# Alternating PSUM pairs, early table requests and half-width projections in a two-attention, two-FFN kernel

## The diff under test

Five things are changed. The gate and up banks of FFN blocks alternate between banks 0, 1 and banks 2, 3 in the order in which PE makes the blocks (0,0), (1,0), (0,1), (1,1), (2,0), ..., but for the first two. The query, key and value projections of sequence 1 in attention A are made for 256 tokens at a time, as those of sequence 0 were. The transposes of the first four tiles of the FFN's layer norm use two banks in turn in place of one. ACT gets a small activation of a function ahead of its first real use: Silu ahead of each FFN and Exp ahead of attention B. The first gate and up products of the second FFN are listed in two halves of two terms each, and the lists of all engines are put in another order in places.

```diff
             if n == 1 and t < TB:
-                return bank[5]
+                return bank[1 if t % 2 else 5]
...
+        def gu_bank(i, b, j):
+
+            first = isinstance(i, int) and (i == 0 or (i, b) == (1, 0))
+            return bank[2 * (b if first else 1 - b) + j]
...
+            def table(silu_next):
+
+                act.activation(idle[:], mhalf[:, :, 0], ACT.Silu if silu_next else ACT.Exp)
...
         PE_A = [
-            ("warm", 0, 4), ("warm", 0, 4), ("warm", 0, 16), ("ln", 0, 0), ("ln", 0, 1), ("ln", 0, 2),
-            ("warm", 0, 4), ("warm", 0, 4), ("ln", 0, 3), ("qkv", 0, 0), ("qkv", 0, 1), ("qkv", 0, 2),
+            ("warm", 0, 4), ("warm", 0, 16), ("ln", 0, 0), ("warm", 0, 4), ("ln", 0, 1), ("warm", 0, 4),
+            ("ln", 0, 2), ("warm", 0, 4), ("ln", 0, 3), ("qkv", 0, 0), ("qkv", 0, 1), ("qkv", 0, 2),
...
-            ("y", 0, 0), ("y", 0, 1), ("y", 0, 2), ("y", 0, 3), ("t", 1, 0), ("t", 1, 1), ("pv", 1, 0),
-            ("ln", 1, 0), ("t", 1, 2), ("pv", 1, 1), ("t", 1, 3), ("ln", 1, 1), ("ln", 1, 2), ("pv", 1, 2),
...
+            ("pv", 0, 3), ("s", 1, 2), ("s", 1, 3), ("y", 0, 0), ("y", 0, 1), ("y", 0, 2), ("t", 1, 0),
+            ("t", 1, 1), ("y", 0, 3), ("pv", 1, 0), ("ln", 1, 0), ("ln", 1, 1), ("t", 1, 2), ("pv", 1, 1),
...
         ACT_FIRST = [
-            ("ln", 0, ("c", 2, 6)), ("ln", 0, ("c", 2, 7)), ("q_out", 0, 0), ("q_out", 0, 1), ("k", 0, 0),
-            ("vT", 0, 0), ("v", 0, 0), ("q_out", 0, 2),
+            ("table", 0, 0), ("ln", 0, ("c", 2, 6)), ("ln", 0, ("c", 2, 7)), ("q_out", 0, 0), ("q_out", 0, 1),
+            ("k", 0, 0), ("vT", 0, 0), ("v", 0, 0), ("q_out", 0, 2),
...
         DVE_ZERO = [
-            ("scale", 0, (0, 0)), ("s", 0, (0, 0)), ("scale", 0, (0, 1)), ("q_out", 0, 3), ("s", 0, (0, 1)),
+            ("q_out", 0, 3), ("scale", 0, (0, 0)), ("s", 0, (0, 0)), ("scale", 0, (0, 1)), ("s", 0, (0, 1)),
...
                 elif what == "qkv":
-                    part = slice(0, SEQ)
+                    half, t = divmod(t, 3)
+                    pe.wait_ge(ln_lo, TB * b + 2 * half + 2)
+                    pe.wait_ge(lo_done, t + 1)
                     if b:
-                        pe.wait_ge(ln_lo, NT)
                         pe.wait_ge(*((a_lo, t + 1) if t < 2 else (a_vt, 1)))
-                    else:
...
+                    part = slice(2 * P * half, 2 * P * half + 2 * P)
+                    cols = slice(SEQ * b + 2 * P * half, SEQ * b + 2 * P * half + 2 * P)
...
-                        if isinstance(i, int) and i == 1:
-                            if b == 0:
-                                continue
-                            pe.wait_ge(f_zd, done)
-                        else:
-                            pe.wait_ge(f_zd, done - 1)
+                        if isinstance(i, int) and i == 1 and b == 0:
+                            continue
+                        pe.wait_ge(f_zd, done - 1)
                         for j in range(2):
-                            gate_up(b, j, i, par, bank[2 * b + j][:], (f_gate, f_up)[j])
+                            gate_up(b, j, i, par, gu_bank(i, b, j)[:], (f_gate, f_up)[j])
```

More of the change, by code:

```diff
@@ L102, in build @@
         mhalf = sb("mhalf", [P, TB, 1])
+        idle = sb("idle", [P, TB])
         small_end = place[0]
@@ L119, in build @@
         ao_lo = sb("ao_lo", [P, NB, SEQ], F32R)
-        idle = sb("idle", [P, TB])
         a_bias = sb("a_bias", [P, 3])
@@ L378, in build @@
         POOL_FIRST = [
-            ("ln", 0, ("a", 2, 7)), ("q", 0, (0, 1)), ("q", 0, (1, 1)), ("q_out", 0, 0), ("q_out", 0, 1),
-            ("k_rot", 0, 0), ("q", 0, (2, 1)), ("q_out", 0, 2), ("q", 0, (3, 1)),
+            ("ln", 0, ("a", 2, 7)), ("q", 0, (0, 1)), ("q", 0, (1, 1)), ("q_out", 0, 0), ("k_rot", 0, 0),
+            ("q_out", 0, 1), ("q", 0, (2, 1)), ("q_out", 0, 2), ("q", 0, (3, 1)),
         ]
         ACT_FIRST = [
-            ("ln", 0, ("c", 2, 6)), ("ln", 0, ("c", 2, 7)), ("q_out", 0, 0), ("q_out", 0, 1), ("k", 0, 0),
-            ("vT", 0, 0), ("v", 0, 0), ("q_out", 0, 2),
+            ("table", 0, 0), ("ln", 0, ("c", 2, 6)), ("ln", 0, ("c", 2, 7)), ("q_out", 0, 0), ("q_out", 0, 1),
+            ("k", 0, 0), ("vT", 0, 0), ("v", 0, 0), ("q_out", 0, 2),
         ]
@@ L421, in build @@
             ("t", 0, (1, 0)), ("s", 0, (2, 1)), ("t", 0, (1, 1)), ("w", 0, 9), ("s", 0, (2, 2)),
-            ("norm", 0, (2, 1)), ("norm", 0, (2, 2)), ("w", 2, 0), ("q_out", 1, 0), ("s", 0, (2, 3)),
+            ("norm", 0, (2, 1)), ("norm", 0, (2, 2)), ("q_out", 1, 0), ("s", 0, (2, 3)), ("w", 2, 0),
             ("pv", 0, (1, 1)), ("norm", 0, (2, 3)), ("s", 0, (3, 0)), ("q_out", 1, 1), ("norm", 0, (3, 0)),
@@ L469, in build @@
             ("s", 0, (1, 3)), ("norm", 0, (1, 2)), ("norm", 0, (1, 3)), ("norm", 0, (2, 0)), ("s", 0, (2, 0)),
[2 rows of a table removed]
+            ("ln", 0, ("c", 3, 2)), ("t", 0, (1, 0)), ("t", 0, (1, 1)), ("s", 0, (2, 1)), ("s", 0, (2, 2)),
+            ("norm", 0, (2, 1)), ("norm", 0, (2, 2)), ("norm", 0, (2, 3)), ("pv", 0, (1, 1)), ("s", 0, (2, 3)),
             ("ln", 0, ("c", 3, 3)), ("s", 0, (3, 0)), ("s", 0, (3, 1)), ("norm", 0, (3, 0)), ("gu", 0, 1),
@@ L557, in build @@
         PE_A = [
-            ("warm", 0, 4), ("warm", 0, 4), ("warm", 0, 16), ("ln", 0, 0), ("ln", 0, 1), ("ln", 0, 2),
-            ("warm", 0, 4), ("warm", 0, 4), ("ln", 0, 3), ("qkv", 0, 0), ("qkv", 0, 1), ("qkv", 0, 2),
+            ("warm", 0, 4), ("warm", 0, 16), ("ln", 0, 0), ("warm", 0, 4), ("ln", 0, 1), ("warm", 0, 4),
+            ("ln", 0, 2), ("warm", 0, 4), ("ln", 0, 3), ("qkv", 0, 0), ("qkv", 0, 1), ("qkv", 0, 2),
             ("qkv", 0, 3), ("ln", 0, 4), ("qkv", 0, 4), ("qkv", 0, 5), ("ln", 0, 5), ("s", 0, 0), ("s", 0, 1),
[8 rows of a table removed]
+            ("s", 0, 2), ("ln", 0, 6), ("v", 0, 0), ("s", 0, 3), ("ln", 0, 7), ("qkv", 1, 0), ("qkv", 1, 1),
+            ("qkv", 1, 2), ("qkv", 1, 3), ("qkv", 1, 4), ("t", 0, 0), ("qkv", 1, 5), ("t", 0, 1), ("s", 1, 0),
[6 rows of a table added]
         ]
@@ L573, in build @@
             ("pow", 0, 0), ("pow", 0, 1), ("pow", 0, 2), ("pow", 0, 3), ("aw", 0, 0), ("aw", 0, 1),
-            ("aw", 0, 2), ("pow", 0, 4), ("bo", 0, 0), ("bo", 0, 1), ("pow", 0, 5), ("pow", 0, 6), ("bo", 0, 2),
-            ("pow", 0, 7), ("aw", 0, 3), ("bo", 0, 3), ("bo", 0, 4), ("gu", 0, 0), ("bo", 0, 5), ("bo", 0, 6),
+            ("aw", 0, 2), ("bo", 0, 0), ("pow", 0, 4), ("bo", 0, 1), ("pow", 0, 5), ("pow", 0, 6), ("bo", 0, 2),
+            ("pow", 0, 7), ("bo", 0, 3), ("aw", 0, 3), ("bo", 0, 4), ("bo", 0, 5), ("gu", 0, 0), ("bo", 0, 6),
             ("pow", 1, 0), ("bo", 0, 7), ("pow", 1, 1), ("pow", 1, 2), ("gu", 0, 1), ("pow", 1, 3),
@@ L581, in build @@
         ACT_A = [
[9 rows of a table removed]
[9 rows of a table added]
         ]
         DVE_A = [
-            ("bn", 0, 0), ("var", 0, 0), ("bn", 0, 1), ("center", 0, 0), ("bn", 0, 2), ("var", 0, 1),
+            ("bn", 0, 0), ("var", 0, 0), ("bn", 0, 1), ("bn", 0, 2), ("center", 0, 0), ("var", 0, 1),
             ("var", 0, 2), ("bn", 0, 3), ("var", 0, 3), ("center", 0, 1), ("center", 0, 2), ("ln", 0, 0),
[6 rows of a table removed]
[6 rows of a table added]
             ("t", 0, 2), ("t", 0, 3), ("rec", 1, 1), ("s", 1, 2), ("s", 1, 3), ("o", 0, 0), ("rec", 1, 2),
             ("v", 1, 0), ("rec", 1, 3), ("y", 0, 0), ("y", 0, 1), ("bn", 1, 0), ("bn", 1, 1), ("var", 1, 0),
[4 rows of a table removed]
-            ("center", 1, 4), ("var", 1, 5), ("y", 1, 3), ("var", 1, 6), ("bn", 1, 7), ("var", 1, 7),
-            ("center", 1, 5), ("ln", 1, 4), ("center", 1, 6), ("z", 0, 0), ("center", 1, 7), ("ln", 1, 5),
-            ("ln", 1, 6), ("ln", 1, 7),
[7 rows of a table added]
         ]
@@ L765, in run_a @@
                     act.wait_ge(f_gate, 1)
-                    silu(0, 0)
+                    silu(0, 0, 0)
+                elif what == "table":
+                    table(t)
                 elif what == "qk":
@@ L794, in run_a, with silu @@
                     act.activation(ao_hi[:, b, :], a_pv_bank(b)[:], ACT.Copy).then_inc(a_oh, 1)
-            def silu(slot, b):
-                act.activation(f_sil[:, slot, :], bank[2 * b][:], ACT.Silu, scale=1.0 / 128.0)\
+            def silu(slot, i, b):
+                act.activation(f_sil[:, slot, :], gu_bank(i, b, 0)[:], ACT.Silu, scale=1.0 / 128.0)\
                    .then_inc(f_silu, 1)
@@ L807, in ffn, with block @@
             def ffn(n):
-                def block(p, slot, b, ups=None, weights=None):
+                def block(p, slot, i, b, ups=None, weights=None):
                     done = NB * NI * n + p
@@ L811, in block @@
                         act.wait_ge(f_gate, done + 1)
-                        silu(slot, b)
+                        silu(slot, i, b)
                     if weights is not None:
@@ L822, in chunk @@
                 def chunk(i, par, last=False):
-                    block(NB * i, 0, 0, NB * i, None if last else (i + 1, 1 - par))
```

(72 more changed lines are left out.)

## The computation

```python
x = x + attn_a(layernorm(x), Wqkv, bqkv, Wo, bo)  # one head of 128, no mask
x = x + ffn(layernorm(x), w_gate, w_up, w_down)   # 512 -> 1376 -> 512
x = x + attn_b(layernorm(x), wq, wk, wv, wo)      # 32 heads, 8 KV heads, rope, causal
x = x + ffn(layernorm(x), w_gate, w_up, w_down)

def ffn(x):
    xf = x / 128.0
    inter = silu(xf @ w_gate.T) * (xf @ w_up.T)
    inter_q = trunc(clip(inter * 128.0, -128.0, 127.0))      # int8
    return trunc(clip((inter_q @ w_down.T) * 128.0, -128.0, 127.0))
```

## The kernel as it stood

| what | before |
|---|---|
| time, median of 3 | 1167.38 us (1167.37 to 1168.48) |
| profiled execution: its own time, its span | 1168.56 us, 1166.6 us |
| PE busy | 1142.9 us, 98% of the span |
| PE weight loads, DVE, ACT, POOL busy | 82%, 73%, 57%, 39% |
| PE's share of the chain that ended last | 90% |
| PE idle, 460 to 940 us (middle of attention B) | 0.0 us |
| PE idle, 0 to 60 us (60.0 less 16.48 less 34.20) | 9.3 us |
| start to start, 256-column matmuls of attention A (from 13.06 us) | 0.12 us |
| start to start, 512-column matmuls of attention A (from 28.76 us) | 0.23 us |
| PE's idle time that ended with f_z (DVE) | two waits of 0.95 us, ended at 85.20 and 1017.12 us |

### One profiled run, no edit

How to read it: one execution, slowest core, us unless ns; L and a number is a source line. 1 busy time by engine, 2 the same in 40 slices (tenths; PEclk the granted TensorE clock), 3 DMA queues, 4 the chain that set the end, 5 groups by cost and what they waited for, 6 DMA issues and landing times.

```text
span 1166.6 us, 18746 instructions
## 1 busy us (share of the span) xinstructions
PE 1142.9 (98%) x5682; PEld 951.6 (82%) x5682; DVE 847.2 (73%) x1998; ACT 660.8 (57%) x1493; POOL 453.8 (39%) x378
## 2 busy tenths in 40 slices
PE   8899999989999999999999999999999999999998
PEld 7678888768888888888888888888888887788886
DVE  7687766987767677677777776767777787767755
ACT  4644342337666766665756765766666677444421
POOL 4424443554333433432632532343343251244422
PEclk9999999999999999999999999999999999999999
DMA  5102211101101100110200110110110010022101
GB/s 176 46 28 82 67 57 39 46 10 46 37 11 37 46 10 18 45 27 0 63 27 0 45 36 9 36 45 9 36 36 18 10 55 1 28 82 80 36 19 55
DMA packets 24665, 45.22 MB, mean 39 GB/s; under 512 B 2864, under 2 KB 3120, under 8 KB 24624
## 3 DMA queue, kind: packets, MB, share of 16 engines
q1 hardware_dynamic: 23760, 43.40, 12.2%
q10 hardware_dynamic: 864, 1.31, 0.3%
HBM read 42.60 MB, written 2.10 MB: 38 GB/s over the span
## 4 chain that ended last, share of the span: by engine, by line
PE 90%; DVE 6%; issue 1%; POOL 1%; ACT 1%; DMA 0%; POOLq 0%; DVEq 0%; ACTq 0%
PE bank L1214 18%; PE bank L1216 18%; PE bank L1215 18%; PE bank L1222 16%; PE bank L1225 8%; PE bank L1466 6%; PE bank L1371 2%; PE bank L1370 2%; DVE xn_tmp L956 1%; PE bank L1235 1%; DVE stats L950 1%; PE bank L1442 1%; DVE xn_lo L962 1%; POOL rstd L638 1%; DVE f_off L1025 1%
## 5 line engine op out<-in xcount | busy, mean ns | idle before, releaser
L899 ACT ACTIVATE prob<-prob,nmax 128x128 f32<-128x128 f32 (+3 forms) x256 | 142.7, 557 | 65.9 <-DVE nmax L1174 65.7
L697 POOL TENSOR_TENSOR rq_cos<-rq_cos,rq_sin 128x512 f32<-128x512 f32 x64 | 82.7, 1293 | 202.7 <-DVE rq_sin L1153 202.6
L650 POOL TENSOR_TENSOR f_val<-f_val,f_sgn 128x512 f32<-128x512 f32 x59 | 76.3, 1294 | 183.5 <-DVE f_val L1030 183.5
L846 ACT ACTIVATE prob<-prob,rec 128x128 f32<-128x128 f32 (+3 forms) x256 | 137.4, 553 | 4.3 <-DVE rec L1198 4.2
L1214 PE MATMUL bank<-xn_hi,wgu_lo 128*128 128x512 f32 x352 | 137.6, 391 | 1.9 <-DVE f_z L1013 1.9
L1182 DVE TENSOR_TENSOR pt_lo<-bank,pt_hi 128x512 fp32r<-128x512 f32 x160 | 109.9, 688 | 40.7 <-ACT pt_hi L908 39.8
L908 ACT ACTIVATE pt_hi<-bank 128x512 fp32r<-128x512 f32 x160 | 94.4, 590 | 79.0 <-PE bank L1466 78.9
L1216 PE MATMUL bank<-xn_hi,wgu_hi 128*128 128x512 f32 x352 | 137.1, 389 | 0.0
L1215 PE MATMUL bank<-xn_lo,wgu_hi 128*128 128x512 f32 x352 | 137.0, 389 | 0.0
L1214 PE MATMUL bank<-xn_hi,wq_lo 128*128 128x512 f32 x256 | 105.1, 411 | 0.8 <-DVE xn_lo L962 0.8
L1174 DVE CUSTOM_DVE_ANT_0 prob<-bank,tab_m 128x256 f32<-128x256 f32 (+2 forms) x192 | 104.6, 545 | 0.3 <-issue 0.3
(11 more groups left out here) (147 smaller groups left out, 2938.5 us busy)
## 6 DMA issues: line engine op xcount, KB each, us to landing
raw<-weights SPq DMA_DIRECT2D x149, 256.0 KB, 2.7
out<-x SPq DMA_DIRECT2D x7, 256.0 KB, 2.0
x<-x ACTq DMA_DIRECT2D x4, 256.0 KB, 5.6
x<-x SPq DMA_DIRECT2D x4, 256.0 KB, 5.5
tab_q<-rope SPq DMA_DIRECT2D x1, 512.0 KB, 3.9
tab_m<-masks SPq DMA_DIRECT2D x1, 384.0 KB, 4.4
raw<-weights ACTq DMA_DIRECT2D x1, 256.0 KB, 6.0
a_bo<-bo SPq DMA_DIRECT2D x1, 256.0 KB, 7.7
```

The source lines that it names most:

```text
L697: pool.tensor_tensor(rq_cos[:, h % 2, :], rq_cos[:, h % 2, :], rq_sin[:, h % 2, :], ALU.add).then_inc(q_sum, 1)
L846: act.activation(prob[k % 2][:, h, 0:w], prob[k % 2][:, h, 0:w], ACT.Copy, scale=rec[:, k, h:h + 1]).then_inc(norm_done, 1)
L899: act.activation(prob[k % 2][:, h, 0:w], prob[k % 2][:, h, 0:w], ACT.Exp, bias=nmax[:, k, h:h + 1], scale=-1.0, accum_out=esum[:, k, h:h + ...
```

## On the chip

Run time went down by 0.52%.

| | before | after |
|---|---|---|
| time, median | 1167.38 us (1167.01 to 1168.48) | 1161.16 us (1160.98 to 1161.52) |
| ratio | | 0.9948, 95% interval 0.9935 to 0.996 |
| profiled execution: time, span | 1168.56 us, 1166.6 us | 1161.52 us, 1159.7 us |
| PE busy | 1142.9 us | 1138.6 us |

The kernel became 6.2 us faster; 7.1 us were forecast. Its rows add up to 6.9 us, which is more than the medians' 6.2 us, because the profiled execution of the kernel before is one of its longer ones, 1.2 us above its median.

What follows compares the result with a forecast made beforehand. TensorE was taken to bound the kernel, busy for 1142.9 of 1166.6 us. Terms of 0.5 + 3 + 1.9 + 2.5, about 8 us, less 0.9 us for new waits, gave 1160.3 us, range 1157 to 1164.2 us.

Steps and rivals of the forecast that it cites:

- Projections by 256 tokens: Sequence 1's projections in attention A: most of a 0.98 us wait goes, more matmuls cost about 0.4 us; together 0.5 us won.
- Border of attention A to the first FFN: Around the FFN's first transposes: some 2 us of PE idle time and 1 us of slow clock won back, 3 us.
- two banks and the earlier normalization: At the FFN's first transposes, where PE idles 1.64 and 1.46 us with one bank: should give back some 2 us.
- Waits for f_z: Block (1,1) of each FFN: with alternating pairs of banks the 0.95 us wait goes, once in each FFN, 1.9 us.
- The Exp request and the slow stretch behind the wait: Ahead of attention B's first softmax: 1.28 us table load leaves the chain, 1.7 us clock loss mostly goes; 2.5 us together.
- The 0.9 us taken off for new waits: Taken off the summed gain of about 8 us for new waits that the rearranged lists may open.

## Looking back

### Why the prediction was near in its sum and wrong in one step

**The main cause.** The gain of 6.2 us is two things. The alternating gate and up banks, put alone into the kernel before, took it from 1167.13 to 1164.2 us (2.9 us): TensorE (PE) no longer waits 0.95 us, once in each FFN, until DVE has read the banks that the next block overwrites. Attention A's part alone (the lists, a second bank for the transposes, projections by 256 tokens) took it to 1163.56 us (3.6 us). Both together took 1161.26 us, against 1161.16 us for the whole change. The rest of the change (the table requests, the halved gate and up products, the rearranged lists of attention B) gives 0.35 us and takes back 0.4 us elsewhere.

**Projections by 256 tokens: forecast 0.5 us, 0.8 us measured** between the same instructions of both traces. The wait of 0.98 us for the last of four tiles went, and 72 matmuls at 0.12 us cost little more than 36 at 0.23 us.

**Border of attention A to the first FFN: forecast 3 us, 2.7 us measured.** Here PE idled 1.64 and 1.46 us for transposes, and the granted clock fell to half behind the first wait. The forecast put 2 us on the idle time and 1 us on the clock. That both belong to it was shown from the other side: the changed kernel with one transpose bank again took 3.3 us more (1164.46 us), with a wait of 2.06 us and the clock at 0.54 for 3.5 us behind it. How much of it is idle time and how much the clock, no run separates. Bank and lists need each other: the bank alone in the kernel before gave 0.9 us, and the lists with one bank made this part 0.62 us longer than before (18.38 us against 17.76 us). The forecast of "two banks and the earlier normalization" named both, rightly.

**Waits for f_z: forecast 1.9 us, 2.5 us measured** with the banks alone (1.21 us in the first FFN, 1.28 us at the second). The mechanism held; the size was short, as a wait of 0.95 us also stretches the matmul before it and the start of the one behind. In the whole change only 2.1 us of it arrive, because the rearranged last unit opens a wait of 1.34 us for a transpose in place of one of 0.69 us.

**The Exp request and the slow stretch behind the wait: forecast 2.5 us, some 0.4 us measured.** This is the step that failed. The prediction had the table load of 1.28 us leave the chain ahead of the second pair of scores, and most of the 1.7 us that the low clock was taken to cost behind that wait go with a shorter wait. Between the two traces, 0.57 us were won up to that pair and 0.16 us lost behind it. The table load did leave the chain (it starts at 230.47 us in the changed kernel), and in the profiled execution the stretch did run at the full clock. But the wait fell from 1.85 to 1.31 us, by 0.54 us and not by 1.28, and the 1.7 us of clock did not arrive at all. Without the request the changed kernel took 1161.91 us (0.75 us more, with overlapping ranges), and with none of attention B's changes 1161.26 us. The load was also not quite inside the wait: it ran from 257.98 to 259.26 us and the wait from 258.54 to 260.39 us.

In place of what was won, GpSimd (POOL) now held DVE up. These are the changed kernel's timelines of POOL and then of DVE:

```profile
252.62 1.26 POOL L709 TENSOR_TENSOR qT_lo<-rq_cos,qT_hi 128x512 fp32r<-128x512 f32 x1 [0.74 <-ACT qT_hi L903]
257.32 1.29 POOL L698 TENSOR_TENSOR xn_tmp<-xn_tmp 128x512 f32<-128x512 f32 x1 [3.44 <-DVE xn_tmp L1139]
```

```profile
253.10 0.92 DVE L1188 CUSTOM_DVE_ANT_0 prob<-prob,tab_m 128x128 f32<-128x128 f32 x1
...
254.75 0.28 DVE L1188 CUSTOM_DVE_ANT_0 prob<-prob,tab_m 128x128 f32<-128x128 f32 x1
...
257.35 1.41 DVE L1188 CUSTOM_DVE_ANT_0 prob<-prob,tab_m 128x128 f32<-128x128 f32 x1
```

One and the same DVE instruction on 128x128 takes 0.28 us when POOL is idle, and where it is held up it ends only after POOL's instruction, which began first: at 253.96 us behind one that ended at 253.88, and at 258.70 us behind one that ended at 258.61 (the maximum is read out at those times). The Trainium skill says this in "SBUF — State Buffer", section "SBUF: two separate sides": a DVE instruction with two SBUF inputs and a GpSimd instruction that reads SBUF share a port pair as an exclusive lock, and the one that starts first keeps it for its whole length. This trace agrees, with 0.92 and 1.41 us against 0.28. So with the softmax 1.3 us earlier, the first of these instructions ran into POOL's low part of q (qT_lo), which it had missed by coming late, and 0.64 us of the 1.28 were gone. The last one held up the row maximum and with it PE for 0.52 us. That it was held up is not new. DVE's timeline of the kernel before has, under the slow stretch:

```profile
263.56 1.39 DVE L1174 CUSTOM_DVE_ANT_0 prob<-prob,tab_m 128x128 f32<-128x128 f32 x1
```

That the clock gave nothing back is read from two instructions that all traces have, the first matmul of the second pair of scores of attention B and a product with pt_lo (the low part of the transposed probabilities) some 690 us later:

| kernel | slow stretch there | DVE held up for 1.4 us | time between, us |
|---|---|---|---|
| before with alternating banks alone | no | no | 690.64 |
| before with the second bank alone | no | no | 690.76 |
| changed, without the Exp request | yes | no | 691.75 |
| changed, with one transpose bank | yes | no | 691.71 |
| before, with both of the change's main parts | yes | no | 691.67 |
| changed | no | yes | 691.84 |
| before | yes | yes | 691.68 |
| before with attention A's part alone | yes | yes | 691.78 |

Either costs about 1.0 to 1.2 us and both together cost no more than one, as losses on parallel paths do. The difference arises at once: the same matmul, forty behind the first of the pair, starts 8.28 us after it with the banks alone (neither loss), 9.27 us with both main parts (slow stretch), 9.32 us in the changed kernel (DVE held up) and 9.31 us in the kernel before (both). (The changed kernel and two of its variants have a slightly other list in this part; that list was not tried by itself.)

The forecast took the whole slow stretch for PE's own loss, 1.7 us; it is worth 1.0 us, and only where the DVE instruction comes through in time. Its price was read from PE's rows alone, without asking what PE would have waited for at the full clock. Even with neither loss that is something, as TensorE's timeline with the banks alone shows:

```profile
257.91 0.30 PE L1220 MATMUL bank<-k_hi,qT_lo 128*128 128x128 f32 x1 [1.85 <-DVE nmax L1180]
...
261.12 0.47 PE L1220 MATMUL bank<-xn_hi,wq_lo 128*128 128x512 f32 x1 [0.31 <-DVE xn_tmp L1131]
```

Nor did a shorter wait decide on the clock. In the changed kernel with one transpose bank the same wait was 1.32 us and the clock fell behind it; in the changed kernel it was 1.31 us and the clock did not; with the banks alone it was 1.85 us and the clock did not fall either. Why it fell in some traces and not in others stays open, and so does which of the two losses the other executions of the changed kernel had.

**The 0.9 us taken off for new waits** were right in kind and too much in size: the 1.34 us wait costs 0.4 us net. **The start**, for which nothing was forecast, came 1.0 us earlier in the changed kernel's trace. Before, the clock is at 0.85 from 10 to 20 us, and in the changed kernel at 1.00. But the kernel before with only the banks alternated, hence with the old start, reached its first projection at 11.59 us at the full clock, and with only the second transpose bank added at 12.89 us with a slow stretch. So this 1.0 us is that of a stretch just ahead of the projections that is slow in two of the three traces of the old order and not in the third. With the new order the first projection starts at 11.38 to 11.90 us in all five traces, though in two of them a batch of four transposes at 6.8 us still takes 1.1 us in place of 0.66. Whether the order of the warm-up matmuls does this was not tried by itself.

That the sum came out near the forecast is luck in part, as the misses cancel. Between the two traces the forecast had 2.1 us too much on attention B and 0.3 us on the border, and too little by 1.0 us at the start, 0.6 us on the waits for f_z, 0.5 us by the sum taken off and 0.3 us on the projections. The medians then lie 0.7 us closer together than the two traces.

### What to carry to other kernels

Before a slow stretch or a wait is counted as a gain, ask what the engine would wait for next if it went: two losses on parallel paths are worth one. Moving a DVE step with two SBUF inputs earlier can put it under a GpSimd instruction that it missed before; look where GpSimd's instructions lie before you price it. A second buffer pays when the order of the lists puts its two users side by side, so change both together and price them together.

### What the runs showed of the hardware

- The mean granted clock differs between executions of the same kernel, and the time with it. The kernel before ran in 1165.45 to 1168.59 us over 17 executions, in groups near 1165.6, 1167.1 and 1168.4 us, with mean granted clocks of 0.997 to 0.998, 0.996 to 0.997 and 0.994 to 0.995. A stretch of 3.4 us at 0.51, as in one of the traces, lowers the mean over the span by some 0.0014 (an estimate from these numbers), so one stretch more or less fits the steps between the groups. Only an execution of the slowest group has a trace, so this is not shown.
- Part of what the change won goes with fewer slow stretches. Near 54 us all three traces with the lists of before have one, and so has the changed kernel with one transpose bank; the four with the new lists and two banks have none. That full clock throughout is the rule for the changed kernel is not shown: its profiled execution has a mean clock of 0.999, three of the other four 0.997, the same as two variants whose traces have a slow stretch in attention B, and all five took 1160.98 to 1161.52 us.
- The idle time before it does not settle whether the clock falls. Ahead of the second pair of scores it fell behind waits of 1.85 us (the kernel before), 2.11, 1.83, 1.81 and 1.32 us, and at the same instruction it did not fall behind waits of 1.85 us with the alternating banks alone, 1.84 us with the second bank alone and 1.31 us in the changed kernel.
- Who wins the shared port is close. With the Exp request taken out, POOL's instruction began at 258.19 and DVE's at 258.22 us, and DVE's took 0.27 us and POOL's 1.44 us. In the changed kernel they began at 257.32 and 257.35 us, and DVE's took 1.41 us. In all eight traces POOL's began 0.03 to 0.04 us ahead; DVE's was held up in three (1.39 to 1.41 us) and came through in five (0.27 us, POOL's 1.44 to 1.46 us). At so small a distance "the one that starts first" does not tell who waits.
- A table load costs 1.28 us and no more in these traces: in the kernel before it ends at 259.26 us (257.98 + 1.28) and the next activation begins at 259.27 us. The Trainium skill's "ScalarE: Activation LUTs", section "What ACT_TABLE_LOAD costs", has some 1283 ns for the load, which the trace confirms, and another 1380 ns of drain, of which there is nothing in this row of events: the activation before the load ended at 257.96 us.
